# A transformer layer pair on one core: how the probabilities of the routed attention are turned

## The edit

The transposes take the other cut of the same 128 x 1024 numbers. Instead of 16 transposes with 64 queries each there are eight with all 128 queries: four for keys 0 to 511, into `h_ps_t0`, and then four for keys 512 to 1023, into `h_ps_t1`. DVE copies the first half of the keys and ACT the second, now into one unbroken half of `h_probs_t`. With that the waits are split too: the first four transposes wait for DVE's copy of the step before, the last four for ACT's; the first half of `attend` waits for DVE's copy, the second for ACT's; and DVE's copy waits only for the first half of the `attend` that read its buffer. `pt_made` still counts two for each step, one after each four.

```diff
-        ps_t = [ps(f"h_ps_t{i}", [P, KT, P // 2]) for i in range(2)]
+        ps_t = [ps(f"h_ps_t{i}", [P, KT // 2, P]) for i in range(2)]
...
                 def turn_probs(b, i):
                     pe.wait_ge(exp_made, b * STEPS + i + 1)
-                    if i >= 1:
-                        pe.wait_ge(pt_kept_dve, b * STEPS + i)
-                        pe.wait_ge(pt_kept_act, b * STEPS + i)
-                    for n in range(KT):
-                        for half in range(2):
-                            rows = slice(half * DH, half * DH + DH)
-                            last = nc.tensor.transpose(ps_t[half][:, n, :], prob[i % 2][rows, n * P:(n + 1) * P], ident[rows, rows])
-                            if n == KT - 1:
-                                last.then_inc(pt_made, 1)
+                    for half in range(2):
+                        if i >= 1:
+
+                            pe.wait_ge((pt_kept_dve, pt_kept_act)[half], b * STEPS + i)
+                        for n in range(KT // 2):
+                            at = (half * (KT // 2) + n) * P
+                            last = nc.tensor.transpose(ps_t[half][:, n, :], prob[i % 2][:, at:at + P], ident[:, :])
+                        last.then_inc(pt_made, 1)
 
                 def attend(b, pair, half):
 
                     qt, k = pair // PAIRS, pair % PAIRS
-                    if half == 0:
-                        pe.wait_ge(pt_kept_dve, b * STEPS + 2 * pair + 2)
-                        pe.wait_ge(pt_kept_act, b * STEPS + 2 * pair + 2)
+                    pe.wait_ge((pt_kept_dve, pt_kept_act)[half], b * STEPS + 2 * pair + 2)
...
-                        nc.scalar.activation(probs_t[i % 4][:, :, DH:], ps_t[1][:, :, :],
+                        nc.scalar.activation(probs_t[i % 4][:, HALF:, :], ps_t[1][:, :, :],
                                              ACT.Identity).then_inc(pt_kept_act, 1)
...
                             if i >= 4:
-                                v.wait_ge(attended, b * STEPS + i // 2 * 2 - 2)
-                            nc.vector.tensor_copy(probs_t[i % 4][:, :, 0:DH], ps_t[0][:, :, :]).then_inc(pt_kept_dve, 1)
+                                v.wait_ge(attended, b * STEPS + i // 2 * 2 - 3)
+                            nc.vector.tensor_copy(probs_t[i % 4][:, 0:HALF, :], ps_t[0][:, :, :]).then_inc(pt_kept_dve, 1)
```

## What the kernel has to compute

```python
def heavy_attn(xq, ctx, scores_kv, rms_g, w_q, w_kv, null_kv, w_out):
    xq = rmsnorm(xq, rms_g)                 # 512 routed queries of a sequence
    ctx = rmsnorm(ctx, rms_g)               # 1024 routed keys and values
    q = (xq @ w_q).reshape(b, -1, HEADS, DH).transpose(0, 2, 1, 3)      # 8 heads of 64
    kv = jnp.einsum('bni,ihd->bhnd', ctx, w_kv)
    k, v = (kv[..., :DH], kv[..., DH:])
    v = v * scores_kv[:, None, :, None]
    ...                                     # one null key and value is put ahead
    sim = jnp.einsum('bhqd,bhkd->bhqk', q * DH ** (-0.5), k)
    attn = jax.nn.softmax(sim, axis=-1)
    o = jnp.einsum('bhqk,bhkd->bhqd', attn, v)
    return o.transpose(0, 2, 1, 3).reshape(b, -1, HDH) @ w_out
```

## Baseline

| | kernel before |
|---|---|
| median of three executions | 4281.34 us |
| profiled execution | 4281.34 us |
| span of its trace | 4279.6 us |
| PE busy | 3973.7 us, 93% |
| PE weight loads | 3279.4 us, 77% |
| DVE busy | 2820.8 us, 66% |
| ACT busy | 1786.0 us, 42% |
| POOL busy | 877.2 us, 20% |
| mean granted clock of PE | 0.97 of full speed |

### One profiled run, no edit

One profiled execution on the slowest core, in us unless ns is written; L12 is line 12 of the kernel. 1 busy time (PEld: TensorE's weight loads), 2 busy tenths in 40 slices (PEclk: granted clock), 3 DMA queues, 4 the chain that ended last, 5 costly groups with the idle time before them and its releaser, 6 DMA issues. The chain is left out here.

```text
span 4279.6 us, 96921 instructions
## 1 busy us (share of the span) xinstructions
PE 3973.7 (93%) x39328; PEld 3279.4 (77%) x39328; DVE 2820.8 (66%) x5012; ACT 1786.0 (42%) x4746; POOL 877.2 (20%) x663
## 2 busy tenths in 40 slices
PE   6788869999999999989999999968999999999998
PEld 5677757888888888878888888857677677677776
DVE  9888857776766767665555566674755646646546
ACT  7434324344433434434444433222544534534434
POOL 0222202222222222222222222211111011111011
PEclk9899979999999999999999999988999999999999
DMA  9688752222223222211222111122012022022021
GB/s 318 168 231 233 208 173 74 83 93 85 82 85 95 83 83 88 86 50 61 67 64 61 60 60 60 45 87 60 19 43 58 9 55 51 16 53 51 16 45 14
DMA packets 341371, 360.91 MB, mean 84 GB/s; under 512 B 23104, under 2 KB 237376, under 8 KB 340928
## 3 DMA queue, kind: packets, MB, share of 16 engines
q1 hardware_dynamic: 262592, 287.52, 22.5%
q0 software_dynamic: 12288, 33.56, 3.7%
q10 hardware_dynamic: 66048, 33.56, 2.9%
HBM read 228.21 MB, written 76.02 MB: 71 GB/s over the span
## 5 line engine op out<-in xcount | busy, mean ns | idle before, releaser
L1684 POOL TENSOR_TENSOR l_prob<-l_prob,l_inv 128x768 f32<-128x768 f32 x256 | 389.6, 1543 | 1690.9 <-DVE l_inv L1641 1690.9
L1235 ACT ACTIVATE l_prob<-l_ps_s,l_neg_max 128x192 f32<-128x192 f32 x1024 | 420.7, 443 | 7.5 <-DVE l_neg_max L1617 7.3
L2237 ACT ACTIVATE h_prob<-h_ps_s,h_neg_max 128x1024 f32<-128x1024 f32 x256 | 285.6, 1116 | 253.4 <-DVE h_neg_max L2311 253.4
L1617 DVE TENSOR_REDUCE l_neg_max<-l_ps_s 128x4 f32<-128x768 f32 x256 | 233.1, 952 | 238.5 <-PE l_ps_s L1004 219.4
L2308 DVE TENSOR_REDUCE h_neg_max<-h_ps_s 128x1 f32<-128x1024 f32 x256 | 312.3, 1220 | 99.7 <-PE h_ps_s L2100 91.0
L2365 DVE COPY h_probs_t<-h_ps_t 128x512 f32<-128x512 f32 x256 | 176.4, 689 | 143.1 <-PE h_ps_t L2112 142.9
L2127 PEld LDWEIGHTS h_ps_o<-h_probs_t,ahead_then_values 128*64 128x64 f32 x4096 | 221.6, 137 | 44.1 <-issue 43.0
L2127 PE MATMUL h_ps_o<-h_probs_t,ahead_then_values 128*64 128x128 f32 x4096 | 252.5, 276 | 0.0
L2112 PEld LDWEIGHTS h_ps_t<-ident,h_prob 64*128 64x128 f32 x4096 | 152.2, 140 | 121.7 <-ACT h_prob L2237 61.0
L1235 ACT ACTIVATION_READ_ACCUMULATOR l_prob<-l_ps_s,l_neg_max 128x1 f32 x1024 | 235.8, 230 | 0.0
L1004 PEld LDWEIGHTS l_ps_s<-l_k_t,l_q_t 64*64 64x64 f32 x6144 | 189.1, 133 | 48.1 <-issue 44.8
(11 more groups left out here) (392 smaller groups left out, 10793.2 us busy)
## 6 DMA issues: line engine op xcount, KB each, us to landing
toep_back<-taps_padded ACTq DMA_DIRECT2D x32, 1024.0 KB, 10.3
x<-xg SPq DMA_DIRECT2D x64, 512.0 KB, 8.7
l_xin<-x SPq DMA_DIRECT2D x128, 256.0 KB, 3.3
l_xres<-x SPq DMA_DIRECT2D x128, 256.0 KB, 3.2
l_val_side<-l_val SPq DMA_DIRECT2D x256, 128.0 KB, 3.1
out_dram<-l_res SPq DMA_DIRECT2D x128, 256.0 KB, 2.0
ahead_then_values<-x SPq DMA_DIRECT2D x126, 256.0 KB, 3.1
xin<-in_L_attn_x_dram SPq DMA_DIRECT2D x32, 768.0 KB, 6.3
```

Source lines behind the costliest of these rows:

```text
L1235: last = nc.scalar.activation(prob[t % 2][:, h, pair, :], ps_s[:, h, pair, BOTH], ACT.Exp, bias=neg_max[:, t % 2, h, pair:pair + 1], accum ...
L1617: nc.vector.tensor_reduce(neg_max[:, t % 2, h, :], ps_s[:, h, :, BOTH], AX_X, ALU.max, negate=True).then_inc(max_made, 1)
L1684: nc.gpsimd.tensor_tensor(mine, mine, spread(inv[:, t % 2, h, :], [1, PAIRS], [0, WIN + P]), ALU.mult).then_inc(p_normed, 1)
L2237: nc.scalar.activation(prob[i % 2][:, :].rearrange("p (a k) -> p a k", a=2), ps_s[i % 2][:, :, :], ACT.Exp, bias=neg_max[:, qt % 2, h:h + ...
```

## Expected

PE, busy 93% of the span, was taken to bound the kernel: 12.0 us added a loop less 5.1 absorbed leaves 6.9, 55 us in eight; 4281.3 + 55 = 4336 us, range 4322 to 4350 (chance 0.76).

## Timing with the edit

The edit cost 1.6% of the run time.

The changed kernel took 4349.69 us (median of four executions, 4347.84 to 4353.15) against 4281.35 before; the ratio is 1.0162, with a 95% interval of 1.0150 to 1.0174. It is slower by 68 us by these medians; 55 were forecast, and 4336 as the time. Over all executions on record, 21 of the changed kernel (4346.62 to 4358.14, median 4352.7) and 24 of the kernel before (4279.5 to 4292.95, median 4287.1), the difference is 66 us.

What follows compares the result with a forecast made beforehand.

Steps and rivals of the forecast that it cites:

- Slots and their price: Transposes of each step: eight pairs at 62 ns before, eight squares at 109 ns after.
- The cost of a turn: Each step's transposes take 0.38 us more of PE, in 256 steps 96 us before anything is absorbed.
- What the waits give back: Split waits and PE's idle time absorb 5.1 of 12.0 us a loop, 1.8 of it at the loop's start.
- Steps 7, 15, 23: PE's wait of 0.44 us ahead of each goes altogether, giving back 1.3 us a loop.
- Steps 5, 13, 21, 29: A small wait ahead of the transposes absorbs 0.12 us in each, 0.5 us a loop.
- The end of a loop: The last turn of a loop waits 0.19 us, which absorbs that much of the added transpose time.
- A wait met costs: Rival: added waits in mid-turn and mid-`attend` cost 46 us, 4382, or a third, 4351; chance 0.10 shared with nothing absorbed.
- Nothing absorbed: Rival: the maximum and exponential chain carries the waits along, all 96 us come, 4378; chance 0.10 shared with waits that cost.
- The larger share of transposes takes clock: Rival: all eight loops slow to 94.9 us's lower clock, about 10 us more, 4346; chance 0.06.
- Faster squares: Rival: squares in the loop run faster than 109 ns; at 62 ns 4268 us, at 82 a draw; chance 0.04.
- all absorbed: Rival: the waits are absorbed wholly, 7.9 of 12.0 us a loop, 33 us added, 4314; chance 0.04.
- What would show it: Signs: eight square records a step at 109 ns, loops of 100 us instead of 93.2, projection wait 0.2 instead of 0.63.

Runs made afterwards that it cites:

- The runs with twelve: Twelve transposes a turn instead of eight, some done twice into the same place: squares in the changed kernel 4449.86 us, pairs in the kernel before 4342.39 us.
- the joined waits: The changed kernel with both copies waited for ahead of the first transpose and the first half of `attend`, as before the change: 4361.16 us.
- the division first: DVE's division put ahead of its copy of turned probabilities in steps 10, 18 and 26: kernel before 4276.11 us, changed kernel 4350.28 us.
- the run with squares around a score pair: The changed kernel with the first of three score products moved between the two groups of four transposes: 4429.1 us.
- its control: The kernel before with the first of three score products moved between its first eight and last eight half-high transposes: 4316.55 us.

## Afterwards

### Why the prediction was right, and where a step missed

The direction, the place, the count of slots and their price held, and the time lay 14 us above the forecast, in its range. The miss is not noise: 12 us of it lie in the loops, and it would have been larger had two things not gone the other way by luck: the clock, which the prediction feared would get worse, and the end of a loop, where it had not seen that changes of shape would fall away.

- *Slots and their price: right.* Eight slots a turn, at 62 ns before and 109 after. The runs with twelve give 47 ns for the difference without any reading of record lengths. The Trainium skill, "TensorEngine Tiling (Array Packing)", Instruction Overhead, gives each matmul an overhead of about 60 cycles. Paid by every instruction, it would have made the merged cut cheaper; nothing of that appeared, since the intervals grew.
- *The cost of a turn: missed.* The step "so each step's transposes take 0.38 us more of PE" took the squares' own pace and left out what stands between them and their neighbours. The turn costs 0.489 more where nothing hides it; a change between whole-array and half-array records costs 0.11 to 0.15 us. In the earlier trace rows each group was read inside itself only, while the trace of before had the price: 0.64 us from a half-high turn to squares beside 0.53 to scores. From turn 8 to turn 10 the old kernel already had squares between half-high records (`turn_null`, `turn_inv`) and both kernels change shape equally often; there the forecast of 0.75 for two turns held, with 0.71 by the first weight loads and 0.81 by the first transposes.
- *What the waits give back.* At the start of a loop turns 0 to 4 took 11.82 us and take 11.47: 0.35 given back, 0.3 forecast. Steps 7, 15, 23: the wait went altogether, as laid out; the interval grew by 0.05 instead of shrinking by 0.06, by the changes of shape. Steps 5, 13, 21, 29: +0.41 instead of +0.26; two changes of shape lie in the interval, and the wait that was read as 0.12 was about twice that (the distance of 0.35 it was read against is one to an `attend`, itself a change of shape; the scores' own is 0.23). Turn 10 to turn 12: +0.38 against +0.33; the projection came at the same 2.09 us after the turn's first weight load, and its wait went from 0.63 to 0.05, where 0.2 was forecast, since PE came to it later.
- *The end of a loop.* From turn 30 to turn 31 the forecast was 0.376 less the wait of 0.19, or +0.19. It was -0.19, from 1.89 to 1.70: the squares of the rows stood between two half-high turns before and stand between square ones now, so two changes of shape fell away.
- *The sum.* A group of eight steps, 8 to 16, grew from 24.89 to 27.42 us: +2.53, against 2.0 forecast. A loop without a stretch at half clock grew by 7.9 from first to last turn, and by 0.57 from its last turn on, 8.5 together (a little less in the last loop). Here the working had a slip: its 12.0 hold the last turn's own 0.376, which lies behind the last start, so its loop should have read 93.2 to 99.8, with 0.38 behind it; the 6.9 in all stand. Over eight loops that is 68 us instead of 55, or 12 to 13 of the 14 missed. The half clock that the old loops had and the new have not took 3 off, and the remaining 4 or so are scatter ahead of the loops and between executions.
- *The rivals.* "A wait met costs": the time of its third, 4351, is the measured one by coincidence, since the joined waits left the undisturbed interval as it was. "Nothing absorbed", 4378: the starts of the loops gave back what was laid out. "The larger share of transposes takes clock": the opposite. All loops with squares ran at granted clock 1.00, even with twelve in a turn, while some of those with pairs had stretches at half clock in their first 20 us, behind PE's longest waits. The Trainium skill, "TensorE: Matmul & The Clock Gate", Part 4, says that transposes don't count as PE being busy in the same way; these loops don't bear that out, though no run has transposes alone. "Faster squares" and "all absorbed": neither occurred.
- *What would show it.* I said the waits for ACT's copy would be left in the middle of turns 1 to 3. None is named; the first four transposes take so long that the copy is just done (3706.47 + 0.59, with turn 1 from 3706.63). At most 0.05 us is left there, by which the eight of turn 1 took longer than others (1.14 for 1.09), and what waits is the turn's start, for the exponential.

That the change of shape costs is shown by one edit made to both kernels, which cost 0.35 us where it adds two changes of shape and 0.05 where it adds none, and by step 30 of the two traces. Why it costs is not shown: the timelines say only that the weight load for the next shape is taken up 0.2 us after the start of the last matmul of the other shape instead of beside it.

### What to carry to other kernels

Before two half-height matmuls are merged into one of full height, count slots and not instructions: the second of a pair that runs beside the first was free. Then look at what stands on either side, since the merged form may be the only one of its shape there, and each change between whole-array and half-array work is a term of the sum. And look for the waits that are left on the busiest engine: the one ahead of the projection measured 0.63 us, and 0.70 were gained by putting the division that PE waited for ahead of a copy that nobody needed yet.

### What the runs showed of the hardware that I had not expected

- A change between records that use all rows and records that use half of them costs 0.11 to 0.15 us of PE time (0.30 for two, by the run with squares around a score pair against its control; 0.11 for the one from turn to scores, by the runs with twelve).
- The two halves of the rows run as two streams: with all transposes of one half issued ahead of all of the other, a score overtook two transposes, and the loss was 0.276 us a turn.
- f32 transposes of 128 columns on all rows took 47 ns more than pairs of 64 columns on half of them, 109 for 62. A straight line through the two leaves 15 ns for a slot without columns, an estimate from two widths.
- No loop of the five kernels with square transposes had a stretch at 1.2 GHz (granted clock 0.50). Of the kernels with half-high ones, three of eight loops had one in before, four with twelve pairs, five with the division first, and all eight in each of the two others. PE's busy time alone does not tell which: with the transposes not alternated it was busy 94% of the span, as in the changed kernel. What decides was not tested.
